# Rows of the first two experts placed by one-hot fp32r matmuls in two parts, both first layers ahead of the gathers

**Trace summary.** The page is one execution under the profiler, slowest core; times in us unless marked ns, Lnnn a source line. Parts: engine busy times, 40 slices in busy tenths (PEclk is TensorE's granted clock), DMA queues, the critical chain, the costliest instruction groups (busy, mean ns, idle before and its releaser), DMA issues.

```text
span 168.0 us, 2644 instructions
## 1 busy us (share of the span) xinstructions
PE 137.4 (82%) x953; PEld 118.9 (71%) x953; DVE 122.3 (73%) x280; ACT 54.0 (32%) x106; POOL 62.0 (37%) x91
## 2 busy tenths in 40 slices
PE   6514199997891869799999997889999999999940
PEld 6503087886781757688888996738989989899730
DVE  0332999999989998658788774116999999985810
ACT  3006254546167000010212012117836527457000
POOL 5202499799708900010532352000041451362031
PEclk9985559999997556999999999999999999999996
DMA  2597699999970000075012102299909999901011
GB/s 61 180 261 174 237 302 246 392 386 388 387 279 13 0 0 0 4 250 250 13 55 62 30 33 71 56 272 331 370 34 271 343 391 318 336 4 59 22 35 46
DMA packets 15235, 29.23 MB, mean 174 GB/s; under 512 B 2474, under 2 KB 2818, under 8 KB 15090
## 3 DMA queue, kind: packets, MB, share of 16 engines
q1 hardware_dynamic: 13116, 26.26, 46.4%
q0 software_dynamic: 1760, 2.58, 4.9%
q10 hardware_dynamic: 342, 0.16, 0.4%
HBM read 24.30 MB, written 5.51 MB: 177 GB/s over the span
## 4 chain that ended last, share of the span: by engine, by line
PE 51%; DVE 27%; DMA 13%; issue 3%; ACT 1%; SPq 1%; POOL 1%; POOLq 0%; DVEq 0%
DVE ring_xs L679 17%; PE pb L1158 15%; DMA rows<-in_x_dram 9%; PE pb L1038 8%; PE pb L1039 7%; PE pb L1179 4%; PE pb L1181 4%; PE pb L1180 4%; DMA xs_dram<-rows,slot_i 3%; PE pb L1084 2%; PE pb L1145 2%; DVE wexp_xsT L658 2%; PE pb L1115 2%; DMA ring_xs<-xs_dram 2%; DVE wt_fill L689 2%
## 5 line engine op out<-in xcount | busy, mean ns | idle before, releaser
L679 DVE TENSOR_TENSOR ring_xs<-iota_b,key_d 128x640 bf16<-128x640 bf16 (+1 forms) x64 | 36.2, 631 | 0.0
L459 POOL DMA_INDIRECT out_dram<-ring_xs x8 | 14.5, 1806 | 45.6 <-DVE ring_xs L869 45.6
L1158 PEld LDWEIGHTS pb<-wexp_xsT,w_sb 128*128 128x128 f32 x256 | 29.5, 192 | 0.4
L1158 PE MATMUL pb<-wexp_xsT,w_sb 128*128 128x128 f32 x256 | 29.7, 275 | 0.0
L959 PE MATMUL pb<-wg,xnT 128*125 128x257 f32 x80 | 19.2, 394 | 0.1
L1038 PE MATMUL pb<-hx,wt_fill 125*125 125x257 f32 x50 | 17.1, 426 | 2.0 <-DVE wt_fill L689 2.0
L863 DVE TENSOR_TENSOR w_lo<-w_sb,w_hi 128x2048 fp32r<-128x2048 f32 x7 | 16.0, 2286 | 3.0 <-ACT w_hi L604 3.0
L1009 PE MATMUL pb<-ring_xs 128*128 128x120 bf16 (+7 forms) x193 | 12.0, 225 | 6.3 <-ACT hx L521 3.6
L959 PEld LDWEIGHTS pb<-wg,xnT 128*125 128x125 f32 x80 | 15.2, 196 | 2.7 <-issue 0.4
L604 ACT CAST w_hi<-w_sb 128x2048 fp32r<-128x2048 f32 x7 | 13.3, 1905 | 11.2 <-PE pb L1181 11.2
L1009 PEld LDWEIGHTS pb<-ring_xs 128*128 128x128 bf16 x193 | 10.8, 108 | 8.0 <-ACT hx L521 3.8
(11 more groups left out here) (134 smaller groups left out, 243.7 us busy)
## 6 DMA issues: line engine op xcount, KB each, us to landing
w_sb<-in_L_ffn_W_dram SPq DMA_DIRECT2D x16, 1024.0 KB, 11.3
xs_dram<-wt_fill SPq DMA_DIRECT2D x1, 2068.0 KB, 11.8
ring_xs<-xs_dram SPq DMA_DIRECT2D x8, 258.5 KB, 4.5
ring_xs<-in_L_ffn_b_dram SPq DMA_DIRECT2D x1, 2048.0 KB, 7.1
rows<-in_x_dram SPq DMA_DIRECT2D x5, 250.0 KB
wg<-in_L_gnn_W_dram SPq DMA_DIRECT2D x2, 512.0 KB, 14.2
a_bc<-in_L_gnn_a_dram SPq DMA_DIRECT2D x1, 512.0 KB, 14.9
bw_bc<-in_L_gnn_b_w_dram SPq DMA_DIRECT2D x1, 256.0 KB, 14.5
```

What stands on the lines that cost most here:

```text
L459: pool.indirect_dma_start(out=out, out_offset=bass.IndirectOffsetOnAxis(ap=xs[:, e, TOK:TOK + 1].bitcast(U32), axis=0), in_=xs[:, e, 0:D], ...
L679: ins = nc.vector.tensor_tensor(to[:, :, c0:c0 + w].rearrange("p c (w t) -> p c w t", t=2), iota_b[:, 0:w].rearrange("p (w t) -> p w t", t ...
L1158: last = nc.tensor.matmul(to, w1_sb[:, e % WBUF, k, f * 128:(f + 1) * 128], xsT[:, e % 2, k, :], start=(k == 0), stop=(k == KB - 1))
```

**Timings so far.**

| | us |
|---|---|
| median of 3 runs | 169.64 (169.46 to 169.77) |
| span of the profiled execution | 168.0 |
| PE busy | 137.4 (82%) |
| DVE busy | 122.3 (73%) |
| POOL busy | 62.0 (37%) |
| ACT busy | 54.0 (32%) |

**Reference program.**

```
nodes: x [625, 512]; edges: src, dst [20000], sorted by dst
h  = layernorm(x) @ W + b_w
w  = exp(leaky_relu(a_src . h[src] + a_dst . h[dst] + b_a, 0.2))
x2 = x + segment_sum(w * h[src], dst) / segment_sum(w, dst)
xn = layernorm(x2)
g  = softmax(xn @ Wr + br);  e = argmax(g), one expert of 8 per node
y  = x2 + g[e] * (relu(xn @ W1[e] + b1[e]) @ W2[e] + b2[e])
W [512, 512]; W1, W2 [8, 512, 512]
```

**Patch.** place() now fills the slots of experts 0 and 1 at once, with a one-hot of 256 columns. Each block's normalised rows are split into a high fp32r part (a copy by ScalarE, high_row) and a low part (a subtraction, by GpSimd for blocks 0 to 3, behind the block's scatter, and by VectorE for block 4), and each is one fp32r matmul. The result lies in two PSUM banks; ScalarE copies one and VectorE the other to the turned rows of both experts. The ranks move from bank 4 to bank 3, which the logits use, so route(b) waits for the slots of block b-1. The experts start with both first layers, then second layer 0 with the turn of expert 2 in its middle. The gathers go in the order 2, 0, 3, 1, 4 to 7, and expert 0's second layer is split into fp32r parts like the others.

```diff
--- before.py
+++ after.py
@@ -58,7 +58,8 @@
 FAR = 65536.0
 BASE = 4096.0
 NO_TOKEN = 1 << 20
-SPLIT_FROM = 1
+SPLIT_FROM = 0
+NEAR = 2
 WBUF = 4
 
 
@@ -95,9 +96,8 @@
         wt_fill = sb("wt_fill", [128, NB * NP])
         fill = wt_fill[:, 0:ROW]
         wt = wt_fill[0:BP, :].rearrange("p (k n) -> p k n", k=NB)
-        diag_place0 = sb("diag_place0", [BP, NB * CAP])
-        diag = diag_place0[:, 0:N].rearrange("p (k n) -> p k n", k=NB)
-        place0 = diag_place0[:, :].rearrange("p (b n) -> p b n", b=NB)
+        diag_tile = sb("diag_tile", [BP, N])
+        diag = diag_tile[:, 0:N].rearrange("p (k n) -> p k n", k=NB)
         sd_low = sb("sd_low", [BP, N])
         wg = sb("wg", [128, KB, D + 2])
         a_bc = sb("a_bc", [128, 2, D])
@@ -127,6 +127,12 @@
         h1_hi = over("wt_fill", KB * D, "h1_hi", [128, 2, KB, CAP])
         w2_lo = over("w2_sb", 0, "w2_lo", [128, WBUF, KB, D])
         h1_lo = over("wexp_xsT", 4 * D, "h1_lo", [128, 2, KB, CAP])
+
+
+        hot_n = over("ring_xs", NE * (ROW + D), "hot_n", [BP, NB, NEAR * CAP])
+        xn_hi = [over("wg", b * D, f"xn_hi{b}", [BP, D]) for b in range(NB - 1)]
+        xn_hi.append(over("a_bc", 0, f"xn_hi{NB - 1}", [BP, D]))
+        xn_lo = over("xn", 0, "xn_lo", [BP, NB, D])
 
         edge_i = sb("edge_i", [128, 2, 2, CH], I32)
         edge_f = sb("edge_f", [128, 2, 2, CH])
@@ -194,9 +200,11 @@
         gen_bank = pb[4]
         agg_bank = [(pb[6], pb[7]), (pb[5], pb[0])]
         turn2_bank = pb[1]
-        logit_bank, rank_bank = pb[3], pb[4]
+        logit_bank = pb[3]
+        rank_bank = pb[3][:, 128:256]
         over_sum = pb[3][0:1, 64:65]
         xsT_bank = [pb[2], pb[1]]
+        place_bank = [pb[2], pb[4]]
         l1_bank = [(pb[3], pb[4]), (pb[5], pb[6])]
         l2_bank = [pb[7], pb[0]]
 
@@ -261,6 +269,11 @@
         agg_done = sem("agg_done")
         xn2_ready = sem("xn2_ready")
         placed = sem("placed")
+        xn_hi_ready = sem("xn_hi_ready")
+        xn_lo_pool = sem("xn_lo_pool")
+        xn_lo_dve = sem("xn_lo_dve")
+        near_placed = sem("near_placed")
+        near_copied = sem("near_copied")
         xn2_turned = sem("xn2_turned")
         xn2T_ready = sem("xn2T_ready")
         b1T_ready = sem("b1T_ready")
@@ -298,6 +311,10 @@
 
         HALVES = [(0, 0), (1, 0)] + [(b, 1) for b in range(NB)] + [(b, 0) for b in range(2, NB)]
 
+        def near(i):
+
+            return place_bank[i][:, :].rearrange("p (k e n) -> p e k n", k=2, e=NEAR)
+
         def copies(b, t):
             return HALVES.index((b, t)) + 1
 
@@ -330,7 +347,7 @@
             def load_slots(r):
 
                 sp.wait_ge(rows_scattered, (r + 1) * (16 * NB))
-                for e in (1, 0, *range(2, NE)):
+                for e in (2, 0, 3, 1, *range(4, NE)):
                     sp.dma_start(xs[:, e, :], xs_dram[e * CAP:(e + 1) * CAP, :]).then_inc(xs_loaded[e], 16)
 
             for e in range(WBUF):
@@ -440,6 +457,11 @@
                 nc.gpsimd.tensor_tensor(rows[:, b, RSTD:RSTD + 1], vare[:, b:b + 1], minus_half[:, :],
                                         ALU.pow).then_inc(rstd_ready, 1)
 
+            def low_row(b):
+                pool.wait_ge(xn_hi_ready, b + 1)
+                nc.gpsimd.tensor_tensor(xn_lo[:, b, :], xn[:, b, :], xn_hi[b][:, :].bitcast(F32),
+                                        ALU.subtract).then_inc(xn_lo_pool, 1)
+
             slot_bound = pool.to_reg(NE * CAP - 1)
             token_bound = pool.to_reg(N - 1)
 
@@ -467,6 +489,8 @@
                 if b + 1 < NB:
                     inv_std(b + 1)
                 scatter_rows(0, b)
+                if b + 1 < NB:
+                    low_row(b)
             scatter_out(0)
             pool.wait_ge(out_written, 16 * NE)
             pool.wait_ge(over_flag, 1)
@@ -572,9 +596,16 @@
                 nc.scalar.activation(gate_e[:, b, :], shifted[:, b, :], ACT.Exp,
                                      accum_out=gsum[:, b:b + 1]).then_inc(gates_exp, 1)
 
+            def high_row(b):
+                act.wait_ge(xn2_ready, b + 1)
+                nc.scalar.copy(xn_hi[b][:, :], xn[:, b, :]).then_inc(xn_hi_ready, 1)
+
             for b in range(NB):
                 copy_x2T(b)
+                if b >= 1:
+                    high_row(b - 1)
                 gate(b)
+            high_row(NB - 1)
 
             def round_act(r):
                 static = isinstance(r, int)
@@ -586,22 +617,28 @@
                     nc.scalar.copy(xsT[:, e % 2, :, :],
                                    xsT_bank[e % 2][:, :].rearrange("p (k n) -> p k n", k=KB)).then_inc(xsT_ready, 1)
 
-                copy_xsT(0)
+                def high_w2(e):
+                    act.wait_ge(w_loaded[e], 32)
+                    if e < 2:
+                        act.wait_ge(agg_done, NB)
+                        act.wait_ge(logits_done, NB)
+                    else:
+                        act.wait_ge(l2_done, e - 1)
+                    nc.scalar.copy(w2_hi[e % 2][:, :, :], w2_sb[:, e % WBUF, :, :]).then_inc(w2_hi_made, 1)
+
+                if static:
+
+                    act.wait_ge(near_placed, 1)
+                    nc.scalar.copy(xsT[:, :, 0:2, :], near(0)).then_inc(xsT_ready, NEAR)
+                    high_w2(0)
+                else:
+                    copy_xsT(0)
                 for e in range(NE):
                     relu(r, e)
-                    if e + 1 < NE and not (static and e == 1):
+                    if e + 1 < NE and not (static and e == 0):
                         copy_xsT(e + 1)
-                    if static and e == 0:
-                        copy_xsT(2)
-                    if static and e + 1 in SPLIT:
-
-                        act.wait_ge(w_loaded[e + 1], 32)
-                        if e + 1 < SPLIT_FROM + 2:
-                            act.wait_ge(agg_done, NB)
-                            act.wait_ge(logits_done, NB)
-                        else:
-                            act.wait_ge(l2_done, e)
-                        nc.scalar.copy(w2_hi[(e + 1) % 2][:, :, :], w2_sb[:, (e + 1) % WBUF, :, :]).then_inc(w2_hi_made, 1)
+                    if static and e + 1 < NE:
+                        high_w2(e + 1)
 
             def relu(r, e):
                 act.wait_ge(l1_half, r * NE + e + 1)
@@ -782,7 +819,7 @@
             def place_first(b):
 
                 dve.wait_ge(slots_ready, b + 1)
-                nc.vector.tensor_scalar(place0[:, b, :], iota_b[0:BP, 0:CAP], rank[:, b:b + 1], emin[:, b:b + 1],
+                nc.vector.tensor_scalar(hot_n[:, b, :], iota_g[0:BP, 0:NEAR * CAP], rank[:, b:b + 1], emin[:, b:b + 1],
                                         ALU.subtract, ALU.is_equal).then_inc(placed, 1)
 
             def find_slot(b):
@@ -811,6 +848,9 @@
             normalise_row(NB - 1)
             find_slot(NB - 1)
             place_first(NB - 1)
+            dve.wait_ge(xn_hi_ready, NB)
+            nc.vector.tensor_tensor(xn_lo[:, NB - 1, :], xn[:, NB - 1, :], xn_hi[NB - 1][:, :].bitcast(F32),
+                                    ALU.subtract).then_inc(xn_lo_dve, 1)
             nc.vector.tensor_reduce(novr[:, :], over[:, :], AX_X, ALU.add).then_inc(over_made, 1)
             dve.wait_ge(over_summed, 1)
             nc.vector.tensor_copy(flags[0:1, 1:2], over_sum).then_inc(over_flag, 1)
@@ -870,23 +910,27 @@
                                                    xs[:, e, 0:D], ALU.mult, ALU.add).then_inc(y_ready, 1)
 
                 if static:
-                    dve.sem_inc(xs_n_ready, 1)
-                    relu(0)
-                    scale_x(1)
-                    scale_x(2)
-                    for e in range(3):
-                        add_b2(e)
+
+                    dve.wait_ge(near_placed, 1)
+                    nc.vector.tensor_copy(xsT[:, :, 2:4, :], near(1)).then_inc(near_copied, 1)
+                    dve.sem_inc(xs_n_ready, NEAR)
+                    split_w2(0)
                 else:
                     normalise(0)
                     normalise(1)
                 for e in range(NE):
-                    if not (static and e == 0):
-                        relu(e)
-                    if e + 2 < NE and not (static and e == 0):
+                    relu(e)
+                    if static and e == 0:
+                        scale_x(2)
+                        add_b2(0)
+                    elif e + 2 < NE:
                         normalise(e + 2)
+                    if static and e == 1:
+                        add_b2(1)
+                        add_b2(2)
                     if e >= 1:
                         finish(e - 1)
-                    if static and e + 1 in SPLIT:
+                    if static and e + 1 < NE:
                         split_w2(e + 1)
                 finish(NE - 1)
 
@@ -1080,6 +1124,8 @@
                 pe.wait_ge(xn2T_ready, b + 1)
                 if b >= 1:
                     pe.wait_ge(hot_ready, b)
+                if b >= 1:
+                    pe.wait_ge(slots_ready, b)
```

(28 more changed lines are left out.)

**Outcome.** Slower: a run takes 3.5% more time than it did.

The changed kernel takes 174.61 us (median of 4 runs, 174.56 to 175.37) against 169.55 us (4 runs, 168.4 to 169.77): a ratio of 1.0346, 95% interval 1.0295 to 1.0397. It is slower by about 5 us. An execution more than 1.5% above the fastest of its kernel counts as slow, and every ratio here leaves such executions out.

The account below looks back on a forecast made before the run. TensorE was taken to bound the kernel from the aggregation on. A start 3.4 us later less a stream 3.5 us shorter came close to nothing, with losses likelier: 169.7 us predicted, range 168.3 to 171.6.

Parts of the forecast that it names:

- what GpSimd's subtraction costs: Before place(3): a GpSimd subtraction of 1.38 us behind the scatter starts place(3) at about 101.65 instead of 99.19 us.
- The queue: TensorE's queue in the last block: the ranks stand behind place(3) and fillers, starting at 103.4 instead of 100.84 us, 2.5 us later.
- After the ranks: Ahead of the experts: VectorE's own subtraction, 0.69 us, before the last placement, and its flag copy, about 0.2 us, delay the start.
- The clock: Risk against the strongest faster case: TensorE's clock falls in the thinner stretch from 100 to 108 us, costing some 2 us.
- The stream of the experts: TensorE from the first first layer to the second expert's second layer end: 17.13 us instead of 20.64, 3.5 us less.
- The gather: The gather, 2.5 us later too, lands by about 113.7 us, before turn(2) needs it at 116.4 us.

**Why the prediction was wrong.**

The main cause of the 5 us is the subtraction that the change gives to GpSimd, four times 1.27 us on 125 x 512 elements. With it left out, and TensorE's matmuls the same in number and size, the kernel took 167.59 us against 168.66 us for the kernel before (ratio 0.9864, 0.9791 to 0.9937); with it, the ratio is 1.0346.

- **The failed step: what GpSimd's subtraction costs.** The prediction charged it with its own length in two queues, GpSimd's and TensorE's, and had the last ranks start 2.5 us later. They start 6.02 us later, counted from the reading of block 1's logits; the stretch between the two is 19.32 us before the change and 25.34 us after it. It did not see that VectorE stands still while GpSimd subtracts: the instructions cand and lg, on 8 columns and 0.23 us long, took 1.5 to 2.0 us in four blocks and ended with the subtraction. These instructions choose each block's expert; the ranks and the later part of the aggregation follow them. Up to the same reading in block 4 the standstill alone cost 3.66 us (21.78 us, against 18.12 us without the subtraction). With the ranks put ahead of place(3), so that only the standstill was left, the stretch to the last ranks was 24.55 us, 4.6 us above the 19.97 us of the kernel without the subtraction. With memsets of the same length in its place, which read nothing, cand and lg took 0.23 us and the stretch was 22.88 us. With one operand of these two in PSUM they took 0.22 us, and the instruction hot behind them took 1.2 to 1.5 us instead.
- **The queue: a real mechanism, but the smaller part.** That place(3) waits for the subtraction and the last ranks wait for place(3) was right. With the memsets, so with nearly this wait alone, the stretch was 2.9 us longer than without the subtraction (predicted 2.5 us; 0.65 us of it is fillers at a lower clock). Beside the standstill it adds only 0.8 us.
- **After the ranks.** VectorE's last subtraction and its flag copy were to delay the start of the experts by 0.9 us more. Measured was 1.39 us, with the fillers at the end taking 1.58 us at a lower clock. With more filler matmuls in TensorE's gaps, and so the clock at 1.00, they took 0.86 us and the delay was 0.97 us, close to the forecast.
- **The clock.** The prediction held a fall of about 2 us possible and left it out of the sum. It came: a mean of 0.72 and 0.77 of 2.4 GHz from 108.9 to 115.8 us, after TensorE had been busy 2.10 of 4.10 us. With filler matmuls in the gaps the clock stayed at 1.00 and the kernel took 173.33 us, 1.3 us less. GpSimd's subtraction isn't the only way to it: with that left out, the clock of the one traced execution was still 0.50 from 103.6 to 107.0 us, behind a gap of 1.96 us in which TensorE waited for VectorE's own subtraction.
- **The stream of the experts,** from the first first layer to the end of expert 1's second layer. It was to be 3.5 us shorter, at 17.13 us. It was 18.29 us, of which 0.88 us is the clock in the two first layers (8.03 us instead of 7.15 us). With fillers it was 17.4 us. So the reorder gives nearly what was forecast when the clock holds, and the time was lost ahead of it.
- **The gather.** It was to land before the turn of expert 2 needs it. It did: VectorE scaled those rows at 118.13 us and the turn came at 121.06 us.

The forecast was a start 3.4 us later and a stream 3.5 us shorter. It became 7.4 us later, counted from the same reading, and 2.35 us shorter, and the time fell outside the range of 168.3 to 171.6 us.

What stays open is how the two causes share the 1.7 us that block 4 adds (3.56 us from its logits to the last ranks, 1.85 us without the subtraction), since they overlap there. A kernel that makes the low parts on VectorE, within its 0.7 us a block, was not run.

**What to carry to other kernels.**

Before work goes to an idle GpSimd, look at which VectorE instructions run at that time: here an instruction of 8 columns with both tensors in SBUF ended only with a GpSimd instruction of 512 columns (1.5 to 2.0 us instead of 0.23 us), and a wait that was cured by moving one operand moved to the next instruction. Charge such work with its length at every place where VectorE is on the chain (here 1.2 us a block for an instruction of 1.27 us), not only in its own queue, and read the maximum beside the median of a small instruction's durations. An idle stretch ahead of a block of matmuls can be charged twice, once as idle time and once as the clock that follows, which was worth 1.3 us here.

**What the runs showed of the hardware.**

The records show VectorE's instruction beginning before GpSimd's and still being held up to the other's end. In block 1 of the changed kernel (start us, busy us, engine, line, operation, tiles, shapes, count, idle before):

```profile
81.09 1.48 POOL L472 DMA_INDIRECT xs_dram<-rows,slot_i  x1 [0.59 <-issue]
...
81.93 1.98 DVE L806 SCALAR_TENSOR_TENSOR cand<-lg,mx,first_slot 125x8 f32<-125x8 f32 x1
82.59 1.29 POOL L462 TENSOR_TENSOR xn_lo<-xn,xn_hi 125x512 fp32r<-125x512 f32 x1
```

cand begins 0.66 us ahead of the subtraction, during GpSimd's scatter ahead of it, and ends at 83.91 us, where the subtraction ends at 83.88 us. The Trainium skill, SBUF — State Buffer, section "SBUF: two separate sides", says that the one that starts first takes the shared ports for its whole instruction. By the recorded starts the trace does not agree here: the standstill is 0.2 to 0.7 us longer than the overlap of the records. Whether GpSimd takes the ports ahead of its recorded start was not tried.
